# Second norm, routing and gates on GpSimd, ScalarE and TensorE, and a place of its own for each part of an expert tile

**Profiler page.** How to read it: one execution, slowest core, us unless ns; L and a number is a source line. 1 busy time by engine, 2 the same in 40 slices (tenths; PEclk the granted TensorE clock), 3 DMA queues, 4 the chain that set the end, 5 groups by cost and what they waited for, 6 DMA issues and landing times. The chain is left out here.

```text
span 239.7 us, 5368 instructions; the slowest of 8 cores (237.2 to 239.7 us)
## 1 busy us (share of the span) xinstructions
PE 206.1 (86%) x1546; PEld 179.2 (75%) x1546; DVE 213.6 (89%) x867; ACT 157.1 (66%) x515; POOL 121.8 (51%) x249
## 2 busy tenths in 40 slices
PE   6997999899299999989786988979776897697996
PEld 6986887687288888778575876877676897596895
DVE  3599799999999999999999999999999999902684
ACT  2446887758146996696775869966626577665471
POOL 4822999942303576342953375882502468638100
PEclk9999999999769999999999999999979799999999
DMA  5792000000000000000000000000000000000000
GB/s 103 171 270 114 1 1 4 0 0 5 0 0 3 1 0 4 0 0 3 1 0 3 3 14 0 1 0 3 1 0 3 11 1 4 0 0 4 0 11 14
DMA packets 3635, 4.53 MB, mean 19 GB/s; under 512 B 643, under 2 KB 3213, under 8 KB 3606
## 3 DMA queue, kind: packets, MB, share of 16 engines
q1 hardware_dynamic: 3174, 3.87, 5.8%
q10 hardware_dynamic: 432, 0.31, 0.8%
HBM read 3.92 MB, written 0.26 MB: 17 GB/s over the span
## 5 line engine op out<-in xcount | busy, mean ns | idle before, releaser
L553 DVE MATCH_REPLACE8 WORK<-TOPV,WORK 128x48 f32<-128x48 f32 (+29 forms) x180 | 76.4, 430 | 0.0
L546 DVE MAX8 TOPV<-WORK 128x8 f32<-128x48 f32 (+29 forms) x180 | 70.7, 434 | 0.0
L1052 PE MATMUL pO<-VX,PT 128*128 128x128 f32 x320 | 49.5, 287 | 0.5
L1010 PE MATMUL pS<-KT,QB 128*128 128x128 f32 (+24 forms) x116 | 41.5, 440 | 5.1 <-ACT S L781 3.8
L1052 PEld LDWEIGHTS pO<-VX,PT 128*128 128x128 f32 x320 | 41.3, 194 | 1.7 <-ACT PT L817 1.5
L453 POOL TENSOR_TENSOR rsum<-ORAW,minus_one 128x4 f32<-128x4 f32 x15 | 15.1, 1009 | 40.1 <-ACT ORAW L822 40.1
L473 POOL TENSOR_TENSOR fu<-fa,fc 128x128 f32<-128x128 f32 x39 | 17.8, 456 | 34.7 <-ACT fc L884 25.9
L817 ACT ACTIVATE PT<-pT 128x128 f32<-128x128 f32 (+3 forms) x64 | 28.0, 437 | 7.5 <-PE pT L1040 7.3
L781 ACT ACTIVATE S<-pS 128x80 f32<-128x80 f32 (+29 forms) x58 | 23.5, 405 | 13.8 <-PE pS L1011 13.7
L797 ACT ACTIVATE SHIFT<-S,NMAX 128x16 f32<-128x16 f32 (+31 forms) x64 | 29.5, 507 | 1.0
L1025 PE MATMUL pT<-w_ident,SHIFT 128*128 128x128 f32 x156 | 29.1, 289 | 0.0
(11 more groups left out here) (174 smaller groups left out, 431.8 us busy)
## 6 DMA issues: line engine op xcount, KB each, us to landing
w_w<-in_w SPq DMA_DIRECT2D x3, 832.0 KB
w_wmod_cols<-in_wmod_cols ACTq DMA_DIRECT2D x2, 128.0 KB, 4.2
xres<-in_x SPq DMA_DIRECT2D x4, 64.0 KB, 3.0
out<-osum SPq DMA_DIRECT2D x4, 64.0 KB, 1.6
xin<-in_x SPq DMA_DIRECT2D x1, 192.0 KB, 4.9
w_wmod_rows<-in_wmod_rows SPq DMA_DIRECT2D x1, 128.0 KB
xin<-in_x SPq DMA_DIRECT2D x1, 64.0 KB, 2.4
w_ident<-in_ident SPq DMA_DIRECT2D x1, 64.0 KB, 3.4
```

What stands on the lines that cost most here:

```text
L546: dve.max(TOPV[:, slot, k, 8 * r:8 * r + 8], source(st, k, r)).then_inc(s["search"], 1)
L553: dve.match_replace(out=WORK[:, st % TURNS, k, 0:n], in_to_replace=TOPV[:, slot, k, 8 * r:8 * r + 8], in_values=source(st, k, r), imm_valu ...
L1010: pe.matmul(bank[:, 0:wide], QB[:, j, :, :], KT[:, g, 0:wide], start=True, stop=False)
L1052: ins = pe.matmul(pO[:, VW * k:VW * k + VW], PT[:, H % 2, P * c:P * c + P], VX[:, c, k % NG, :], start=c == 0, stop=c == blocks - 1)
```

**Timings so far.**

| | before |
|---|---|
| time, median of three runs | 241.86 us |
| profiled execution, its own time | 241.52 us |
| its span, slowest core | 239.7 us (cores: 237.2 to 239.7) |
| PE busy | 206.1 us, 86% |
| DVE busy | 213.6 us, 89% |
| ACT busy | 157.1 us, 66% |
| POOL busy | 121.8 us, 51% |
| mean granted TensorE clock | 0.971 to 0.978 of full speed |

**Reference program.**

```python
h = layernorm(x) * (1 + ca) + sa
scores = q @ k.T / sqrt(8)                  # 16 heads, causal
vals, idx = top_k(scores, 32)               # all others become -inf
y = softmax(masked) @ v @ Wo.T + bo
x = x + ga * y
h = layernorm(x) * (1 + cb) + sb
s = softmax(h @ gate_w.T)
_, idx = top_k(s + gate_b, 2)               # the weights are s at idx
oe = silu((h @ w1 + b1) * (h @ w3 + b3)) @ w2 + b2     # for each expert
x = x + gb * (sum(rw * oe) + shared_expert(h))
```

**Patch.** For chunks 0 to 2 the residual add of the second norm becomes a matmul with the identity into the same bank as the output projection; its mean and sum of squares come from two ScalarE passes with an accumulator, the root and the normalisation from GpSimd; the final add is again an identity matmul and a copy by ScalarE. Reciprocal, biased scores, masks and weights of the routing go to GpSimd; VectorE keeps the row maximum, the top two and their index. The routing scores are split into three bf16 parts on GpSimd, so that gates are selected with bf16 matmuls (selb, rwTb). Three input normalisations and the gate rows go to GpSimd as well, part of the modulation to ScalarE. An expert tile's biases are added by a bf16 matmul of three parts, and one ScalarE instruction evacuates its 384 columns. In place of slots common to the engines, PLACED gives each part (up, down, linear, tanh, product, weigh) of an expert tile a place per engine and step, with four fe and three fu, ft and fh buffers in place of two. WORK gets three buffers and LEFT two; last_u and last_h lie in S. The spare matmuls of KEEP_BUSY for "hidden", "route" and "rows" of chunks 0 to 2 and for "norm" of chunk 2 are gone.

```diff
+LINEAR = 4
+HIDDEN = 3
+PARTS = 3
...
-SLOTS = FT + 3
-SLOTS_IN = {7: (0, 0, 0, 2), 8: (1, 1, 1, 1), 9: (1, 0, 0, 0), 10: (1, 1, 2, 1), 11: (1, 1, 1, 3), 12: (1, 2, 2, 1), 13: (1, 4, 0, 1), 14: (1, 0, 1, 4), 15: (2, 2, 0, 1)}
-SLOTS_LATE = (2, 1, 1, 0, 1, 0, 2)
...
-BESIDE = {1: ((4, 'inputs', 0),), 6: ((22, 'norm', 0),), 7: ((4, 'scale', 0), (19, 'logits', 0), (30, 'route', 0)), 9: ((29, 'norm', 1),), 10: ((8, 'scale', 1),), 11: ((0, 'logits', 1), (17, 'route', 1)), 12: ((9, 'finish', 0),), 14: ((0, 'norm', 2), (9, 'scale', 2), (13, 'logits', 2), (16, 'route', 2), (29, 'finish', 1))}
...
+PLACED = {
+    "PE": {
+        (3, 1): "bias", (5, 8): "project0", (5, 20): "norm0", (7, 1): "rows0", (7, 9): "up", (7, 15): "up", (8, 0): "up",
+        (8, 5): "up", (8, 15): "down", (8, 19): "down up down up down", (9, 5): "project1", (9, 9): "down up",
+        (9, 10): "norm1", (9, 15): "down", (10, 0): "down up", (10, 5): "up up", (10, 6): "rows1",
+        (10, 19): "down up down up down", (11, 5): "up up down", (11, 19): "down down up up", (12, 5): "down up up down",
+        (12, 19): "down down up down up up", (13, 2): "project2", (13, 5): "down", (13, 7): "norm2",
+        (13, 19): "down down rows2", (14, 2): "up up", (14, 4): "gather12", (14, 5): "up up down", (14, 6): "down",
+        (14, 15): "up up down up up down up up down up", (15, 5): "gather13 down down up down up up", (15, 6): "down",
+        (15, 15): "down up up down up down up down down", (15, 18): "down", (15, 20): "gather14", (16, 1): "down down",
+        (16, 7): "down",
+    },
+    "ACT": {
+        (2, 20): "bias", (5, 8): "project0 lift0", (5, 9): "square0", (5, 20): "norm0", (6, 0): "router0", (7, 0): "rows0",
+        (7, 9): "linear", (7, 20): "tanh linear", (8, 9): "tanh linear linear", (8, 13): "tanh tanh",
+        (8, 20): "linear linear tanh", (9, 1): "project1", (9, 4): "lift1", (9, 5): "square1", (9, 9): "tanh linear norm1",
+        (9, 10): "tanh", (9, 14): "router1", (9, 20): "linear", (10, 5): "rows1", (10, 9): "tanh linear",
+        (10, 13): "linear tanh tanh", (10, 20): "linear linear tanh tanh", (11, 9): "linear linear", (11, 13): "tanh tanh",
+        (11, 20): "finish0 linear linear tanh tanh", (12, 9): "linear linear", (12, 13): "tanh tanh linear",
+        (12, 20): "tanh linear linear project2", (13, 0): "lift2", (13, 1): "square2", (13, 5): "norm2", (13, 6): "tanh",
+        (13, 9): "tanh router2", (13, 15): "rows2", (13, 20): "linear linear tanh tanh",
+        (14, 10): "linear linear tanh tanh linear linear linear tanh linear tanh tanh linear",
+        (14, 16): "tanh finish1 linear linear tanh linear",
+        (15, 10): "tanh tanh tanh linear linear linear linear tanh tanh tanh linear", (15, 21): "tanh tanh linear",
+        (16, 3): "tanh",
+    },
+    "POOL": {
+        (1, 18): "zero1 zero2", (2, 18): "bias zero3", (3, 18): "gates", (4, 18): "attention",
+        (5, 21): "spread2 sel lift0 experts0 root0 experts1", (6, 16): "router0 spread3 pick0", (7, 16): "product",
+        (8, 16): "weigh product weigh product product weigh weigh",
+        (9, 16): "product product weigh lift1 root1 weigh product weigh router1",
+        (10, 16): "pick1 product weigh product product weigh weigh",
+        (11, 16): "product product weigh weigh product product weigh weigh",
+        (12, 16): "product product weigh weigh product product weigh weigh product",
+        (13, 16): "weigh product product lift2 root2 weigh router2 weigh pick2",
+        (14, 13): "product product weigh weigh product product weigh weigh product product product weigh weigh weigh product",
+        (15, 13): "weigh product product product weigh product weigh weigh weigh product product product weigh weigh weigh product product",
+        (16, 8): "weigh weigh product weigh",
+    },
+}
+BESIDE = {6: ((18, 'logits', 0),), 7: ((0, 'route', 0),), 9: ((19, 'logits', 1), (28, 'route', 1)), 13: ((11, 'logits', 2), (17, 'route', 2))}
...
+def ordered(engine, st):
+    placed = PLACED[engine]
+    at = 0
+    for piece in pieces(st):
+        yield from named(placed.get((st, at), ""))
+        yield piece
+        at += 1
+    yield from named(placed.get((st, at), ""))
...
-        WORK = sb("WORK", [P, TURNS, TILES, N])
+        WORK = sb("WORK", [P, DEEP, TILES, N])
         SHIFT = sb("SHIFT", [P, DEEP, TILES, N])
-        LEFT = sb("LEFT", [P, DEEP, TILES, N], BF16)
+        LEFT = sb("LEFT", [P, TURNS, TILES, N], BF16)
...
+        fe = sb("fe", [P, LINEAR, 3 * P])
+        fu = sb("fu", [P, HIDDEN, P])
+        ft = sb("ft", [P, HIDDEN, P])
+        fh = sb("fh", [P, HIDDEN, P])
...
+            def split_scores(c):
+                pool.tensor_copy(rparts[:, 0, :], score[:, :]).then_inc(s["split"], 1)
+                pool.wait_ge(s["split"], SPLIT * c + 1)
+                pool.tensor_tensor(rlow[:, :], score[:, :], rparts[:, 0, :], ALU.subtract).then_inc(s["split"], 1)
+                pool.wait_ge(s["split"], SPLIT * c + 2)
+                pool.tensor_copy(rparts[:, 1, :], rlow[:, :]).then_inc(s["split"], 1)
+                pool.wait_ge(s["split"], SPLIT * c + 3)
+                pool.tensor_tensor(rparts[:, 2, :], rlow[:, :], rparts[:, 1, :], ALU.subtract).then_inc(s["split"], 1)
+            def last_scores():
+                pool.wait_ge(s["rexp_done"], NC_)
+                pool.wait_ge(s["inverse"], 1)
+                pool.tensor_scalar(score[:, :], rexp[:, :], rinv[:, :], 1.0, ALU.mult, ALU.mult).then_inc(s["last_score"], 1)
+                pool.wait_ge(s["last_score"], 1)
+                split_scores(FINAL)
...
+            def minus_mean(c):
+                pool.wait_ge(s["lifted"], c + 1)
+                pool.tensor_scalar(nmean2[:, :], sum2[:, :], -1.0 / D, 1.0, ALU.mult, ALU.mult).then_inc(s["ln2"], 1)
+            def scale_2(c):
+                pool.wait_ge(s["squared"], c + 1)
+                pool.tensor_scalar(var2[:, :], ssq2[:, :], 1.0 / D, EPS, ALU.mult, ALU.add).then_inc(s["ln2"], 1)
+                pool.wait_ge(s["ln2"], 3 * c + 2)
+                pool.tensor_tensor(rstd2[:, :], var2[:, :], minus_half[:, 0:1], ALU.pow).then_inc(s["ln2"], 1)
+                pool.wait_ge(s["ln2"], 3 * c + 3)
+                pool.tensor_scalar(xn2[:, :], x2[:, c, :], nmean2[:, :], rstd2[:, :], ALU.add, ALU.mult).then_inc(s["xn2_done"], 1)
...
+            def biased_scores(c):
+                pool.wait_ge(s["rexp_done"], c + 1)
+                pool.tensor_tensor(rinv[:, :], rtotal[:, :], minus_one[:, 0:1], ALU.pow).then_inc(s["pick"], 1)
+                pool.wait_ge(s["pick"], PICKS * c + 1)
+                pool.tensor_scalar(score[:, :], rexp[:, :], rinv[:, :], 1.0, ALU.mult, ALU.mult).then_inc(s["pick"], 1)
+                pool.wait_ge(s["pick"], PICKS * c + 2)
+                pool.tensor_tensor(rbias[:, :], score[:, :], col("gb"), ALU.add).then_inc(s["route"], 1)
+                split_scores(c)
+            def pick(c):
+                pool.wait_ge(s["top"], 2 * c + 2)
+                pool.tensor_copy(ridf[:, :], ridx[:, 0:2]).then_inc(s["pick"], 1)
+                pool.wait_ge(s["pick"], PICKS * c + 3)
+                pool.tensor_scalar(rhit[:, 0, :], col("iota"), ridf[:, 0:1], 1.0, ALU.is_equal, ALU.mult).then_inc(s["pick"], 1)
+                pool.tensor_scalar(rhit[:, 1, :], col("iota"), ridf[:, 1:2], 1.0, ALU.is_equal, ALU.mult).then_inc(s["pick"], 1)
+                pool.wait_ge(s["pick"], PICKS * c + 5)
+                pool.tensor_tensor(rhit[:, 0, :], rhit[:, 0, :], rhit[:, 1, :], ALU.add).then_inc(s["pick"], 1)
+                pool.wait_ge(s["pick"], PICKS * c + 6)
+                after(pool, s["rwT_full"], c)
+                pool.wait_ge(s["ones"], 5)
+                pool.wait_ge(s["padded"], 3)
+                pool.wait_ge(s["split"], SPLIT * (c + 1))
+                pool.tensor_tensor(routed(rw), rparts[:, :, :], rhit[:, 0, :].unsqueeze(1).to_broadcast([P, PARTS, E]), ALU.mult)\
+                    .then_inc(s["rw_done"], 1)
...
-                after(pool, s["h_done"], T - 1)
-                pool.tensor_tensor(fu[:, T % 2, 0:w], fa[:, T % 2, 0:w], fc[:, T % 2, 0:w], ALU.mult)\
+                after(pool, s["h_done"], T - HIDDEN + 1)
+                pool.tensor_tensor(fu[:, T % HIDDEN, 0:w], fe[:, T % LINEAR, 0:w], fe[:, T % LINEAR, P:P + w], ALU.mult)\
                     .then_inc(s["u_done"], 1)
...
+            def logits_max(c):
+                dve.wait_ge(s["log_full"], c + 1)
+                dve.tensor_reduce(rneg[:, :], MID[:, 0:E], AX_X, ALU.max, negate=True).then_inc(s["rneg_done"], 1)
+            def top_two(c):
+                dve.wait_ge(s["route"], c + 1)
...
+            def last_routing():
+                dve.wait_ge(s["rexp_done"], NC_)
+                dve.reciprocal(rinv[:, :], rtotal[:, :]).then_inc(s["inverse"], 1)
...
+                for _ in top_two(FINAL):
+                    yield
...
+                dve.wait_ge(s["rwT_full"], FINAL)
```

(106 more changed lines are left out.)

399 lines of the change are left out of this document (185 added, 214 removed).

**Estimate beforehand.** The prediction took VectorE to bound the kernel until the search ends. Its terms summed as 241.9 - 11.5 - 2 + 0.5 + 1 = 229.9 us, range 226 to 235.

**After the run.** The edit saved 5.7% of the run time.

The changed kernel took 228.06 us (median of four runs, 227.91 to 228.26) against 241.78 us: 0.943 of the time, with an interval of 0.942 to 0.945. It is 13.7 us faster. The prediction was 229.9 us.

What follows compares the result with a forecast made beforehand.

Steps and rivals of the forecast that it cites:

- VectorE bounds the kernel until the search ends: Up to the search's end: VectorE busy 24.00 of every 24 us, so each microsecond off its queue comes off the time.
- 11.5 us leave the queue before the search ends: VectorE's queue: 8.7 us from chunks 0 to 2, input normalisations 1.2, modulation 0.3, wide copy 0.2, gate rows 1.4.
- Other engines and new waits take back 1 us: Engines keeping up with VectorE, plus new waits at steps 14 and 15: 1 us given back.
- 2 us saved behind the search: Behind the search, where VectorE idles 7.7 us until ORAW: only late parts stand there now, 2 us saved.
- GpSimd's chain of five small operations in the last routing: Last chunk's routing: a GpSimd chain beside VectorE's own gives up to 0.5 us back.
- a product less per tile: TensorE: gains a bias product and drops one float32 pass, about even, but must do the same in less time.
- The strongest way to slower: Fixed expert places: TensorE waits on GpSimd, VectorE starves 0.4 us at 36 tiles; 14 us back, 244 us; slower 0.05.

**Why the prediction was right, and which of its terms were mis-sized.**

The main cause of the 13.7 us is that VectorE, the bound of the kernel for 198 of its 240 us, was relieved of all but a few operations between its search instructions. They had taken 9.7 us of its queue, start to start, and take 0.8 now; the search got 9.6 us shorter, 198.3 to 188.7 us. With 48 such operations on scratch data put back on VectorE and nothing else changed, the kernel took 235.4 us, 7.4 us back, and its search was 7.8 us longer. The other 1.8 us of the search's gain came by shorter waits, of which 1.4 us had been a wait for a WORK buffer; the changed kernel has one buffer more.

The second cause is the order behind the search. VectorE reads the last attention output (ORAW) 3.9 us behind the search in place of 7.3. With the expert parts at slots common to the engines again, the routing of chunks 1 and 2 later, and VectorE's relief kept, that wait was 8.2 us and the kernel took 232.45 us, 4.4 us more, its search being 189.0 us. The third is the bf16 gates of the last chunk: with float32 ones there, the last stage is 1.10 us longer on every core.

By stages, the 13.7 us are 9.6 in the search, 3.4 until ORAW, 0.2 and 1.15 behind it, less 0.4 by a later start; medians over the cores, they add up to within 0.3 us. The runs' 7.4, 4.4 and 1.1 us are not shares of the 13.7, as the second one includes a wait longer than the kernel before had.

Point by point:

- **VectorE bounds the kernel until the search ends, so what leaves its queue comes off the time.** Right in the main. From 120 to 168 us it was busy for 24.00 of every 24 us before and after, and its waits inside the search are 2.4 and 2.0 us. Putting 9.6 us of work back, start to start, made the search 7.8 us longer and the kernel 7.4 us slower.
- **11.5 us leave the queue before the search ends.** The mechanism was right and the term too large: 8.9 us left. The prediction added up the durations of the rows. An instruction of VectorE that does not depend on its neighbour starts before the neighbour has ended: a mask of 128x8 lasts 0.22 us, and the next instruction starts 0.13 us after it; where it had to wait for its neighbour the step was 0.26 us. Most of the operations stood between independent search instructions. The Trainium skill, "VectorE: DVE Perf Modes", section "Two Vector instructions with no wait between them", says that a held instruction, one whose operands start in another quarter of the partitions than those before it, starts only when every earlier Vector instruction has finished. The operands here all start in the same quarter, so these instructions are not held, and the trace agrees: one starts 0.09 us before the mask ahead of it has ended.
- **Other engines and new waits take back 1 us.** The sum came out better, by two things that the prediction did not have. New waits did arise, not at steps 14 and 15 but before 28 us, where VectorE had got ahead of the scores: 2.0 us in the changed kernel, 0.3 us with the work put back. Against that, the waits of the kernel before, 2.4 us, went, 1.4 of them for a WORK buffer. So the waits fell by 0.4 us in all. Later than 28 us no score came late, with TensorE at 19.6 and 21.1 of 24 us busy from 120 to 168 us. That the search came out at 9.6 us for a forecast of 10.5 is partly luck: 2.6 us too much relief against 1 us of give-back that did not show in the sum, and 0.5 us less in waits and the search's own steps.
- **2 us saved behind the search, as only late parts of expert tiles stand there.** Right in its cause, too small: 3.4 us, from 7.3 to 3.9. Before, the last probabilities took their turn on TensorE behind whole expert tiles, each a round of at least 1.85 us over GpSimd. Two things together shorten it. Chunk 2 is routed a step earlier: with common slots, that and fewer late slots took the wait from 8.2 to 5.3 us. What is left between that run and the changed kernel, down to 3.9, is the place of its own for each part. Moving the seven late slots of the kernel before ahead, without either, took 252.9 us, in part because TensorE's granted clock fell to 0.72 to 0.94 there.
- **GpSimd's chain of five small operations in the last routing costs up to 0.5 us.** It cost nothing, as it ran beside VectorE's own chain: from the reciprocal to the product that gives the weights it is 1.94 us before and after. The stretch ahead of it, from ORAW to the reciprocal, even went from 6.7 to 6.5 us, as VectorE no longer negates the row maximum in an operation of its own.
- **Left out: the bf16 gates in the last stage.** The prediction dealt with a product less per tile only inside the search, where TensorE is 20.6 to 21.4 of 24 us busy. In the last chunk four gates stand between the routing rows and VectorE's first product with them, 0.40 us in place of 1.16. The last stage became 1.15 us shorter, 1.10 of it from this.
- **The strongest way to slower: TensorE waits for GpSimd ahead of a score, and VectorE starves.** It did not happen in the changed kernel. The waits that did arise beyond 30 us when the slots were common again, 3.3 and 1.5 us, were at VectorE's own routing operations, not at scores.

So the forecast of 229.9 us was 1.8 us too slow, and its misses partly cancelled: the search was 0.9 us too hopeful in sum (10.5 against 9.6), the start 0.4 us later than before, and all behind the search 3.3 us too careful (1.5 saved against 4.75). That the time came so near owes something to luck.

**What to carry to other kernels.**

Price an operation that stands between independent instructions of a saturated engine by the step from its start to the next start, not by its duration; the row's mean overstates it, here by 2.6 us in 11.5. Expect the relieved engine to meet waits that its work had hidden: 9.6 us put back on VectorE lengthened the search by 7.8 us only. When work is moved off such an engine, look next at what stands in TensorE's order ahead of the last result that the bound engine needs: here 3.4 us lay there, and in the kernel before, pushing more work ahead of it cost 11 us instead. In a tail with one chain, look at the products on the way: the operand type of the 13 gate products there was worth 1.1 us. What it was worth inside the search, no run shows.

**What the runs showed of the hardware.**

The recorded duration of VectorE's search instructions is no measure of their pace. On the slowest core of each profile the mean is longer after the change (mean ns, before and then after):

```profile
L546 DVE MAX8 TOPV<-WORK 128x8 f32<-128x48 f32 (+29 forms) x180 | 70.7, 434 | 0.0
```

```profile
L739 DVE MAX8 TOPV<-WORK 128x8 f32<-128x48 f32 (+29 forms) x180 | 72.0, 456 | 0.0
```

434 ns became 456 ns, 5% more over 180 instructions; yet the search's own instructions, start to start, sum to 186.0 us before and 185.9 us after (medians; 185.86 to 186.19 us over the cores of either kernel). The change need not be what makes the difference: the same mean runs from 430 to 466 ns over the cores of the kernel before, from 430 to 529 ns over those of the changed kernel, and from 432 to 437 ns in the run with the operations put back. Whoever compares means alone would look for a slowdown that is not there. Why the recorded durations differ from core to core is open.

In these traces, the step from one start to the next is what an operation costs: 0.13 us for a 128x8 mask of 0.22 us between independent instructions, and 0.26 us where the next one waits for it.
